# Relative attention: the row maxima are subtracted by GpSimd and VectorE instead of TensorE

## What was changed

The maxima are no longer split, turned and subtracted in PSUM. GpSimd subtracts them in SBUF for the first two heads of a slot in one operation of 1024 columns, VectorE for the last two in two operations of 512 columns, each before the turn. ScalarE now copies both bias pairs of a slot; before, VectorE copied the second. The order of TensorE within a slot was bias pair, score pair, turn, values, bias pair, score pair, turn; it is now both turns, values, both bias pairs, both score pairs, and the ring follows that order.

```diff
-        for pair in range(2):
-            for kind, u in (("R", n + AHEAD), ("S", n + LEAD), ("T", n)):
+        for kind, u in (("T", n), ("R", n + AHEAD), ("S", n + LEAD)):
+            for pair in range(2):
                 if live(u):
                     ring[kind, u, pair] = len(ring)
...
-                def row_parts(pair):
...
-                    link(pool.tensor_copy(z[0], mx[:, a]))
-                    link(pool.tensor_tensor(mr[:, a], mx[:, a], z[0], ALU.subtract))
-                    link(pool.tensor_copy(z[1], mr[:, a]))
-                    pool.tensor_tensor(z[2], mr[:, a], z[1], ALU.subtract).then_inc(rows_split, 1)
+                def shift(n):
+
+                    pool.wait_ge(max_done, 4 * n + 2)
+                    pool.tensor_tensor(t[:, n % 4, 0:2], t[:, n % 4, 0:2], bc(mx[:, n % 4, 0:2], T), ALU.subtract
+                                       ).then_inc(shifted_p, 1)
...
-                    pe.wait_ge(max_done, 4 * n + 2 * pair + 2)
+                    if pair == 0:
+                        pe.wait_ge(shifted_p, n + 1)
+                    else:
+                        pe.wait_ge(shifted_v, 2 * n + 2)
...
-                    if pair == 0:
-                        pe.wait_ge(rows_ready, n // 2 + 1)
-                    for e in range(2):
-                        r = 32 * (2 * pair + e)
-                        ins = pe.matmul(ps[:, e].rearrange("p (j i) -> p j i", j=TILES), minus[r:r + 3],
-                                        mrow[r:r + 3, n // 2 % 2, n % 2].unsqueeze(1).to_broadcast([3, TILES, 128]),
-                                        start=False, stop=True, skip_group_check=True)
+                            ins = pe.transpose(ps[:, e, j * 128:(j + 1) * 128], t[:, n % 4, 2 * pair + e, j * 128:(j + 1) * 128],
+                                               ident[:])
...
-                    if live(n + AHEAD):
-                        biases_of(n + AHEAD, 0)
-                    if live(n + LEAD):
-                        scores(n + LEAD, 0)
-                    if live(n):
-                        turned(n, 0)
-                    if n % 2 and task(n):
+                    for pair in range(2):
+                        if live(n):
+                            turned(n, pair)
+                    if task(n):
                         misc(n)
                     if live(n - BEHIND):
                         values(n - BEHIND)
-                    if live(n + AHEAD):
-                        biases_of(n + AHEAD, 1)
-                    if live(n + LEAD):
-                        scores(n + LEAD, 1)
-                    if live(n):
-                        turned(n, 1)
-                    if n % 2 == 0 and task(n):
-                        misc(n)
+                    for pair in range(2):
+                        if live(n + AHEAD):
+                            biases_of(n + AHEAD, pair)
+                    for pair in range(2):
+                        if live(n + LEAD):
+                            scores(n + LEAD, pair)
...
-                    a_.copy(rp[:, n % 2, 0:2, 0:c], psR[ring["R", n, 0] % RING][:, :, 0:c]).then_inc(rel_taken_a, 1)
+                    a_.copy(rp[:, n % 2, 2 * pair:2 * pair + 2, 0:c], psR[ring["R", n, pair] % RING][:, :, 0:c]
+                            ).then_inc(rel_taken, 1)
...
                 for n in range(FIRST, LAST):
-                    if live(n + AHEAD):
-                        take_biases(n + AHEAD)
                     if live(n):
                         probabilities(n, 0)
-                    if n % 2 and task(n):
-                        rows(n)
+                        probabilities(n, 1)
+                    if task(n):
+                        misc(n)
                     if live(n - BEHIND) and (n - BEHIND) % 4 == 3:
                         gather(n - BEHIND)
-                    if live(n):
-                        probabilities(n, 1)
-                    if n % 2 == 0 and task(n):
-                        misc(n)
+                    if live(n + AHEAD):
+                        take_biases(n + AHEAD, 0)
+                        take_biases(n + AHEAD, 1)
...
+                def shift(n):
+
+                    for g in (2, 3):
+                        v.wait_ge(max_done, 4 * n + g + 1)
+                        v.tensor_scalar(t[:, n % 4, g], t[:, n % 4, g], mx[:, n % 4, g:g + 1], None, ALU.subtract
+                                        ).then_inc(shifted_v, 1)
+
                 for n in range(FIRST, LAST):
+                    if task(n):
+                        misc(n)
                     if live(n + LEAD):
                         highest(n + LEAD, 0)
-                    if live(n + AHEAD):
-                        take_biases(n + AHEAD)
-                    if live(n + LEAD):
                         highest(n + LEAD, 1)
-                    if n % 2 == 0 and task(n):
-                        misc(n)
+                        shift(n + LEAD)
```

More of the change, by code:

```diff
@@ L2997, in relative_attention @@
     NS = NB * SLOTS
-    AHEAD, LEAD, BEHIND = 6, 3, 1
+    AHEAD, LEAD, SHIFT, BEHIND = 6, 3, 2, 1
     FIRST, LAST = -SLOTS, NS + SLOTS
@@ L3014, in task @@
         if n % 2:
-            pair = (n + 1) // 2
-            return ("m", pair) if 0 <= pair < NS // 2 else None
+            return None
         kind, b = EVEN.get(n % SLOTS), n // SLOTS
@@ L3041, in relative_attention @@
         ident = st.sb("ident", [128, 128])
-        ident16 = st.sb("ident16", [128, 128], BF16)
         wq = st.sb("wq", [128, 128])
@@ L3057, in relative_attention @@
         plus = st.sb("plus", [128, 128], BF16)
-        minus = st.sb("minus", [128, 128], BF16)
         xT = st.sb("xT", [128, T])
@@ L3072, in relative_attention @@
         t = st.sb("t", [128, 4, 4, T])
[L3073 to L3076, removed]
+        mx = st.sb("mx", [128, 4, 4])
         va = st.sb("va", [128, 2, TILES, WV])
@@ L3102, in relative_attention @@
         rel_ready = st.sem("rel_ready")
-        rel_taken_a = st.sem("rel_taken_a")
-        rel_taken_v = st.sem("rel_taken_v")
+        rel_taken = st.sem("rel_taken")
         rel_stored = [st.sem(f"rel_stored{j}") for j in range(4)]
@@ L3108, in relative_attention @@
         max_done = st.sem("max_done")
-        rows_split = st.sem("rows_split")
-        rows_ready = st.sem("rows_ready")
+        shifted_p = st.sem("shifted_p")
+        shifted_v = st.sem("shifted_v")
         turned_ready = st.sem("turned_ready")
@@ L3188, in store_biases @@
                     it = n % 4
-                    sp.wait_ge(rel_taken_a, n + 1)
-                    sp.wait_ge(rel_taken_v, n + 1)
+                    sp.wait_ge(rel_taken, 2 * n + 2)
                     if n >= 4:
@@ L3228, in _ @@
                 pool.memset(pos[:].rearrange("p a g t -> p (a g t)"), 0.0).then_inc(set_done, 1)
-                pool.memset(mz[:].rearrange("p a k g r -> p (a k g r)"), 0.0).then_inc(ones_ready, 1)
                 pool.memset(plus[:], 1.0).then_inc(ones_ready, 1)
-                pool.memset(minus[:], -1.0).then_inc(ones_ready, 1)
                 pool.memset(rest[:], 0.0).then_inc(pool_step, 1)
@@ L3280, in lay_out @@
                                        ).then_inc((laid_k if w else laid_q)[s].sem, 16)
-                def row_parts(pair):
[L3284 to L3288, removed]
-                    link(pool.tensor_copy(z[0], mx[:, a]))
-                    link(pool.tensor_tensor(mr[:, a], mx[:, a], z[0], ALU.subtract))
-                    link(pool.tensor_copy(z[1], mr[:, a]))
-                    pool.tensor_tensor(z[2], mr[:, a], z[1], ALU.subtract).then_inc(rows_split, 1)
+                def shift(n):
+                    pool.wait_ge(max_done, 4 * n + 2)
+                    pool.tensor_tensor(t[:, n % 4, 0:2], t[:, n % 4, 0:2], bc(mx[:, n % 4, 0:2], T), ALU.subtract
+                                       ).then_inc(shifted_p, 1)
                 for n in range(FIRST, LAST):
                     i, b = n % SLOTS, n // SLOTS + 1
-                    if n % 2 and task(n):
-                        row_parts(task(n)[1])
+                    if live(n + SHIFT):
+                        shift(n + SHIFT)
                     if 0 <= b < NB:
@@ L3322, in _ @@
                 pe.wait_ge(const_in, 16 * NCN)
-                pe.wait_ge(ones_ready, 3)
+                pe.wait_ge(ones_ready, 1)
                 pe.wait_ge(weights_ready, 1)
@@ L3334, in room @@
                             pe.wait_ge(exp_done, 2 * u + half + 1)
-                        elif half == 0:
-                            pe.wait_ge(rel_taken_a, u + 1)
                         else:
-                            pe.wait_ge(rel_taken_v, u + 1)
+                            pe.wait_ge(rel_taken, 2 * u + half + 1)
                     return psR[x % RING]
@@ L3393, in turned @@
                     ps = room("T", n, pair)
-                    pe.wait_ge(max_done, 4 * n + 2 * pair + 2)
+                    if pair == 0:
+                        pe.wait_ge(shifted_p, n + 1)
```

(26 more changed lines are left out.)

## What the kernel has to compute

```python
def _L0_attn_ref(x, Wqkv, bqkv, Wr, br):
    ...
    content = jnp.einsum('bhik,bhjk->bhij', q, k) / scale
    idx = jnp.arange(s)
    offsets = jnp.clip(idx[None, :] - idx[:, None], -w, w) + w
    rp = jnp.einsum('bhik,rk->bhir', q, Wr) + br
    pos = jnp.take_along_axis(rp, jnp.broadcast_to(offsets, (b, h, s, s)), axis=-1)
    attn = jax.nn.softmax(content + pos, axis=-1)
    out = jnp.einsum('bhij,bhjk->bhik', attn, v)
    return out.transpose(0, 2, 1, 3).reshape(b, s, d)
```

## Where the time went without the edit

| what | value |
|---|---|
| median time of 3 runs | 5089.37 us |
| span of the profiled execution | 5141.8 us |
| TensorE busy, whole span | 3630.8 us (71%) |
| VectorE busy, whole span | 2498.4 us (49%) |
| GpSimd busy, whole span | 1745.0 us (34%) |
| ScalarE busy, whole span | 1689.8 us (33%) |

### Its profile

The page is one execution under the profiler, slowest core; times in us unless marked ns, Lnnn a source line. Parts: engine busy times, 40 slices in busy tenths (PEclk is TensorE's granted clock), DMA queues, the critical chain, the costliest instruction groups (busy, mean ns, idle before and its releaser), DMA issues. The chain is left out here.

```text
span 5141.8 us, 78397 instructions
## 1 busy us (share of the span) xinstructions
PE 3630.8 (71%) x26871; PEld 2271.8 (44%) x26910; DVE 2498.4 (49%) x6284; ACT 1689.8 (33%) x3293; POOL 1745.0 (34%) x2260
## 2 busy tenths in 40 slices
PE   7917999999887586389898486354535572888655
PEld 4904556666567364234343265252235350222234
DVE  4524335555543375544544365633343813777671
ACT  1703334444335121244444121232104110655411
POOL 4852112222158253433332144452026151211114
PEclk9956559988988697589999698667657655999855
DMA  4537558887644204122321302332033342111124
GB/s 146 81 78 213 162 166 244 254 241 223 193 123 51 69 11 132 43 67 53 75 54 39 84 9 90 97 88 65 0 105 63 93 96 81 56 62 60 61 81 96
DMA packets 476660, 515.10 MB, mean 100 GB/s; under 512 B 46166, under 2 KB 434076, under 8 KB 473948
## 3 DMA queue, kind: packets, MB, share of 16 engines
q1 hardware_dynamic: 397724, 432.65, 28.6%
q0 software_dynamic: 75104, 71.31, 7.7%
q10 hardware_dynamic: 3456, 6.29, 0.3%
HBM read 304.19 MB, written 236.21 MB: 105 GB/s over the span
## 5 line engine op out<-in xcount | busy, mean ns | idle before, releaser
L3489 ACT ACTIVATE a_pT<-a_psR 128x1024 f32<-128x1024 f32 x256 | 262.3, 1024 | 525.6 <-PE a_psR L3403 525.6
L3596 DVE CUSTOM_DVE_ANT_0 a_t<-a_psR,a_pos 128x512 f32<-128x512 f32 x512 | 332.3, 687 | 211.0 <-PE a_psR L3374 79.3
L1704 DVE TENSOR_REDUCE a_mx<-a_psR 128x2 f32<-128x1024 f32 x256 | 301.0, 1219 | 99.9 <-PE a_psR L1543 88.4
L3397 PE MATMUL a_psR<-a_ident,a_t 128*128 128x128 f32 x2048 | 339.2, 319 | 7.2 <-ACT a_pT L3489 6.0
L1635 ACT ACTIVATE a_pT<-a_psR 128x1024 f32<-128x1024 f32 x256 | 261.1, 1025 | 220.8 <-PE a_psR L1561 217.5
L3397 PEld LDWEIGHTS a_psR<-a_ident,a_t 128*128 128x128 f32 x2048 | 267.4, 162 | 102.0 <-issue 59.4
L3289 POOL CAST a_mz<-a_mx 128x8 bf16<-128x8 f32 x64 | 13.9, 218 | 755.1 <-DVE a_mx L3596 686.0
L4373 POOL DMA_INDIRECT X<-m_ys,m_xi x156 | 244.8, 1570 | 56.0 <-issue 44.6
L3605 DVE COPY a_rp<-a_psR 128x766 f32<-128x766 f32 (+1 forms) x128 | 113.7, 889 | 285.9 <-PE a_psR L3358 277.3
L1230 DVE TENSOR_REDUCE a_mx<-a_psR 128x1 f32<-128x512 f32 (+1 forms) x256 | 147.4, 618 | 169.2 <-PE a_psR L1012 168.6
L938 POOL TENSOR_SCALAR_AFFINE_SELECT a_pT<-a_pT 128x256 f32<-128x256 f32 (+1 forms) x192 | 104.4, 544 | 336.4 <-ACT a_pT L1117 330.6
(11 more groups left out here) (560 smaller groups left out, 9299.3 us busy)
## 6 DMA issues: line engine op xcount, KB each, us to landing
PR<-a_rp SPq DMA_DIRECT2D x96, 766.0 KB, 5.5
a_pos<-PR SPq DMA_DIRECT2D x64, 768.0 KB, 6.7
a_pos<-PR SPq DMA_DIRECT2D x64, 512.0 KB, 6.2
a_spreadi<-INV SPq DMA_DIRECT2D x32, 512.0 KB, 8.0
PR<-a_rp SPq DMA_DIRECT2D x32, 510.0 KB, 5.1
XS<-in_XS_fill_dram SPq DMA_DIRECT2D x6, 2574.0 KB, 13.4
m_xs<-XS SPq DMA_DIRECT2D x24, 528.0 KB, 5.5
r_wgu<-in_L_wgu_dram SPq DMA_DIRECT2D x64, 192.0 KB, 2.4
```

What stands on the lines that cost most here:

```text
L1704: v.tensor_reduce(mx[:, u // 4 % 2, u % 4, 2 * pair:2 * pair + 2], psR[x % RING][:], AX.X, ALU.max, negate=True).then_inc(max_done, 1)
L3397: pe.matmul(ps[:, e, j * 128:(j + 1) * 128], t[:, n % 4, 2 * pair + e, j * 128:(j + 1) * 128], ident[:], start=(j == 0), stop=False, is_tr ...
L3489: a_.activation(pT[:, n % PTB, 2 * pair:2 * pair + 2], psR[ring["T", n, pair] % RING][:], ACT.Exp).then_inc(exp_done, 1)
L3596: v.tensor_tensor_reduce(out=t[:, n % 4, g], in0=psR[ring["S", n, pair] % RING][:, e], in1=pos[:, it, g], scale=1.0, scalar=-3e38, op0=ALU ...
```

## Forecast, written ahead of the run

The prediction took TensorE to bound the relative attention, with the transfers second. From 5089 us it took 132 us of removed TensorE work and added 27 us for the new order: 4984 us, range 4915 to 5070.

## On the chip

The kernel now needs 3.3% less time.

The changed kernel takes 4912.69 us (median of four runs, 4908.5 to 4917.68), the kernel before 5090.55 us beside it: 177.9 us less, a ratio of 0.9669 with a 95% interval of 0.9638 to 0.97. The profiled execution of after spans 4910.7 us, that of before 5141.8 us. In these two profiles the turning transposes run from 422.5 to 1140.7 us after and from 425.3 to 1382.4 us before, 718 us against 957, so the 231 us between the spans lie in the touched function. Runs of the kernel before that took over 1.5% longer than the fastest one beside them count as slow and are left out of the medians that the experiments are compared with.

The account below looks back on a forecast made before the run.

Parts of the forecast that it names:

- 132 us for matmuls taken from TensorE: Relative attention: removing the subtracting matmuls, 112.0 us, and the turning of the maxima, 19.7 us, saves 132 us, nearly all on the path.
- 27 us for the new order: Relative attention's slots: taken off the gain because both bias copies follow each other on ScalarE; 0.2 us in each of 128.
- Both windows that the forecast rested on: Two 200 us stretches of the relative attention, TensorE busy 197.14 and 192.29 us, read as TensorE being the bound.
- An eighth of two 794 ns copies: Wait charged for the two bias copies on ScalarE: 0.2 us in each of 128 slots, 27 us off the gain.
- The feared wait: Next slot's first turn needs the second bias copy: 0.2 us a slot charged; at worst 1.2 us, 5111 us; slower 0.10.
- Engines with room: Added attention work fits: GpSimd about 2.3 us a slot, VectorE 176 us at most, ScalarE 3.6 us of over 5 us.
- The transfers: Second bound in the attention: DMA share rises from 0.84 to 0.96 if the 200 us stretch shrinks to about 175.

## Review

### Why the prediction was right or wrong, point by point

**The direction held; the time came out at the edge of the range, and partly by luck.** The forecast was 4984 us with a range of 4915 to 5070: 132 us for matmuls taken from TensorE, less 27 us for the new order, so 105 us off 5089 us. Measured were 4912.69 us beside 5090.55 us, 178 us less and 2 us below the range. The main cause of the outcome is twofold. A slot, one of the 128 steps of the attention stage, fell from 6.25 to 5.44 us at full clock (2.4 GHz), 104 us in all. The remaining 74 us are, by subtraction, time that TensorE before spent below full clock, for the most part at the 1.2 GHz level. That the 104 us match the forecast's 105 us is luck: the 132 us were too much (the moved subtraction alone took 77 us off the slots), and the 27 us had the wrong sign (the new order took off the other 27).

**The step that failed: time was summed at whatever clock the rows had, and the clock was no term of the sum.** Both windows that the forecast rested on gave the clock, 0.67 and 0.93, but only their busy times, 197 and 192 of 200 us, were read, as a sign that TensorE is the bound. Before, TensorE lost some microseconds behind a wait for loaded biases, and up to 110 us at half clock followed, in which a slot took 11.05 us. Two runs that leave the slot at full clock as it was show what this cost. The new order, both bias copies on ScalarE and the maxima still subtracted by TensorE, kept a slot at 6.26 us and the clock at 1.00 from 510 us on, and took 5005.39 us, 77 us less. The kernel before with less than half of its bias bytes stored and loaded kept a slot at 6.20 us and the clock at 1.00 from 480 us on, and took 5004.03 us, 78 us less. The kernel after still drops now and then (0.96 and 0.97 in its windows), which fits the 74 us.

The Trainium skill, page "TensorE: Matmul & The Clock Gate", section "Why this matters for your kernels", says that idle gaps between bursts of matmuls bring the throughput down. The traces agree as far as the drop goes: the window before it has TensorE busy for 7.10 of 10 us. In the two runs that kept the clock at 1.00 no wait of TensorE for another engine between 500 and 1100 us was over 0.7 us; in the kernel before the longest was 2.1 us. What ends a long stretch at half clock stays open. With the subtracting matmuls left out of the old order the stretches below full clock were some 40 us at most, and in the kernel after some 20 us, though the waits remained; no run singled out what brings the clock back.

**The 132 us of removed matmuls were oversized.** They were busy time at mixed clocks: the subtracting matmuls, 112.0 us of it, take 100.7 us where the new order keeps the clock up. With the old order kept and the subtraction moved to GpSimd and VectorE, a slot at full clock fell by 0.60 us, from 6.25 to 5.65, 77 us in all, and the kernel took 5009.17 us, 73 us less. With the new order on both sides it fell by 0.82 us, from 6.26 to 5.44, 105 us, and the time from 5005.39 to 4912.69 us.

**The new order was charged 27 us; at full clock it cost nothing with the old subtraction and went with a shorter slot with the new one.** An eighth of two 794 ns copies in each of 128 slots is 25 us, not 27. The feared wait is there, and larger: TensorE's score matmuls stand idle for 44.1 us between 500 and 1100 us until ScalarE has copied a bias pair, some 0.4 us a slot where 0.2 us were charged. But the new order also puts the two bias pairs next to each other, and they run side by side: twelve matmuls in 0.51 us, where each pair of six alone took 0.51 us. This was not in the forecast. The Trainium skill, page "TensorE: Matmul & The Clock Gate", section "Part 3: Packing small matmuls", says that matmuls with small contraction run concurrently when they sit in different row groups; the trace agrees. What the overlap is worth in time is not shown. The new order with the old subtraction, by TensorE, has it too, and its slot stayed at 6.26 us. With the new subtraction the slot is 5.44 us in the new order and 5.65 us in the old one, but there VectorE also still copied the second bias pair and kept TensorE's score matmuls waiting. With the values split in two, one half behind each bias pair, the kernel took 4983.66 us, 71 us more, but other pairs ran side by side instead and the wait for VectorE grew (33.1 us against 11.4).

**Engines with room: right for the outcome, though both prices were off.** GpSimd's 1024 columns took 1893 ns where 2.3 us were forecast. VectorE's subtraction was put at no more than 687 ns and took 863 ns in the mean; there was room for it, as VectorE still sat idle for 201.6 us before its max operations.

**The transfers: the share was right, and they do hold the kernel back.** 0.96 was forecast, 0.96 and 0.97 measured. VectorE's waits for loaded biases between 500 and 1100 us grew from 23.1 to 53.1 us. With less than half of the bias bytes the changed kernel took 4852.64 us, 60 us less, and its stage 670 us in place of 718, so this limit is worth some 50 to 60 us.

### What to carry to other kernels

Read the granted clock beside the busy share before calling TensorE the bound: at half clock it looks fully busy, and a change that only keeps it from waiting can pay as much as one that takes work away. Sum the removed work at one clock, and count time below full clock as a term of its own. When matmuls use few rows of the array, those on different rows can run side by side if they stand next to each other; whether the kernel gains by it depends on what waits behind them, so measure it by itself.

### What the hardware showed that was not expected

The subtraction on VectorE has no fixed price. The tile view gives minimum, median and maximum in ns. In the old order with the new subtraction:

```profile
L3605 DVE TENSOR_SCALAR a_t<-a_t,a_mx x256: 469/481/1411, 415.8 to 1225.7; 128x512 f32<-128x512 f32 x128
```

In the kernel after, the same instruction on the same shapes:

```profile
L3586 DVE TENSOR_SCALAR a_t<-a_t,a_mx x256: 473/972/1191, 415.5 to 1136.2; 128x512 f32<-128x512 f32 x128
```

The median doubles from 481 to 972 ns. In the timeline of after, for one slot, GpSimd's subtraction runs from 1004.17 to 1006.06 us, and VectorE's two operations start at 1005.17 us and take 1.93 us together. The Trainium skill, page "SBUF — State Buffer", section "Who interferes with whom", says that a `tensor_scalar` of VectorE can contend with GpSimd for a shared pair of ports, and that the one that issues first then blocks the other. The two medians and that overlap in time fit it. In the old order a bias copy of VectorE stands between: in one slot GpSimd's operation runs from 1041.77 us for 1.89 us, and VectorE's two start at 1044.97 us and take 0.88 us together. No run took GpSimd's operation away alone.
